# Two fp16 parts of h from one accumulating multiply instead of a scan and an accumulating multiply

**Profile.** One profiled execution on the slowest core, in us unless ns is written; L12 is line 12 of the kernel. 1 busy time (PEld: TensorE's weight loads), 2 busy tenths in 40 slices (PEclk: granted clock), 3 DMA queues, 4 the chain that ended last, 5 costly groups with the idle time before them and its releaser, 6 DMA issues.

```text
span 2870.0 us, 80376 instructions
## 1 busy us (share of the span) xinstructions
PE 2429.5 (85%) x27014; PEld 1276.4 (44%) x27014; DVE 1863.8 (65%) x15066; ACT 1445.5 (50%) x8454; POOL 31.5 (1%) x34
## 2 busy tenths in 40 slices
PE   4989878888888888888888888888888888888887
PEld 4764465444444444444444444444444444444443
DVE  5557687666666666666666666666666666666666
ACT  4432135555555555555555555555555555555554
POOL 0000031000000000000000000000000000000000
PEclk9999989999999999999999999999999999999999
DMA  6010000000000000000000000000000000000000
GB/s 242 17 37 0 0 1 7 2 2 2 2 2 2 2 2 2 2 2 2 2 2 2 2 2 2 2 2 2 2 2 2 2 2 2 2 2 2 2 2 16
DMA packets 12882, 27.68 MB, mean 10 GB/s; under 512 B 1971, under 2 KB 9654, under 8 KB 10422
## 3 DMA queue, kind: packets, MB, share of 16 engines
q1 hardware_dynamic: 10406, 22.02, 2.2%
q10 hardware_dynamic: 2064, 0.55, 0.1%
HBM read 21.52 MB, written 1.05 MB: 8 GB/s over the span
## 4 chain that ended last, share of the span: by engine, by line
ACT 42%; PE 32%; DVE 16%; issue 9%; DMA 1%; SPq 0%; DVEq 0%; ACTq 0%
ACT work L641 25%; PE psum L473 15%; DVE work L951 12%; ACT work L632 12%; ACT psum L634 5%; PE psum L477 5%; PE psum L388 4%; PE psum L332 3%; PE psum L444 2%; PE psum L345 1%; DVE work L866 1%; DMA work<-in_adj_dram 1%; DVE FT L904 1%; PE psum L452 1%; PE psum L368 1%
## 5 line engine op out<-in xcount | busy, mean ns | idle before, releaser
L444 PE MATMUL psum<-MASKT,identity_b 128*128 128x448 bf16 x6076 | 1477.5, 350 | 0.0
L473 PEld LDWEIGHTS psum<-work,MASK 128*128 128x128 f16 x12288 | 598.9, 97 | 1186.0 <-DVE work L951 1171.9
L473 PE MATMUL psum<-work,MASK 128*128 128x1 f16 x12288 | 776.8, 166 | 345.0 <-DVE work L951 343.8
L632 ACT ACTIVATE work<-psum 128x1 f32<-128x1 f32 x2048 | 350.2, 171 | 1120.0 <-PE psum L477 1120.0
L641 ACT ACTIVATE work<-psum,work 128x2 f32<-128x2 f32 x2048 | 721.3, 352 | 2.8 <-issue 2.8
L477 PE MATMUL psum<-work,MASK 128*128 128x1 f16 x6144 | 670.2, 168 | 0.0
L948 DVE TENSOR_SCALAR work<-work 128x1 f32<-128x1 f32 x2048 | 314.1, 153 | 485.8 <-ACT work L636 485.8
L951 DVE TENSOR_TENSOR_SCAN work<-work 128x3 f16<-128x3 f32 x2048 | 340.6, 166 | 294.9 <-ACT work L641 6.0
L444 PEld LDWEIGHTS psum<-MASKT,identity_b 128*128 128x128 bf16 x6076 | 436.0, 95 | 183.1
L477 PEld LDWEIGHTS psum<-work,MASK 128*128 128x128 f16 x6144 | 493.3, 96 | 0.0
L961 DVE SCALAR_TENSOR_TENSOR work<-psum,work 128x1 f32<-128x1 f32 x2048 | 428.1, 209 | 0.0
(11 more groups left out here) (144 smaller groups left out, 1096.0 us busy)
## 6 DMA issues: line engine op xcount, KB each, us to landing
work<-in_adj_dram SPq DMA_DIRECT2D x16, 1024.0 KB, 5.0
work<-in_L_ffn_Wd_dram SPq DMA_DIRECT2D x4, 512.0 KB, 5.9
out_dram<-work SPq DMA_DIRECT2D x4, 256.0 KB, 2.3
work<-in_L_ffn_bd_dram SPq DMA_DIRECT2D x1, 512.0 KB, 6.2
W<-in_L_ffn_W_dram ACTq DMA_DIRECT2D x1, 256.0 KB, 2.8
watt<-in_L_gnn_w_att_dram ACTq DMA_DIRECT2D x2, 64.0 KB, 6.9
work<-in_L_gnn_Wq_dram SPq DMA_DIRECT2D x1, 64.0 KB, 8.2
Wfc<-in_L_gnn_W_fc_dram ACTq DMA_DIRECT2D x1, 64.0 KB, 5.6
```

What stands on the lines that cost most here:

```text
L444: nc.tensor.matmul(bank(b)[:, HALF:CH], identity_b[:], MASKT[:, part % NGATE, 0:CH - HALF], start=False, stop=False, skip_group_check=True)
L473: nc.tensor.matmul(into, Vparts[:, gate, part, :], h_steps[:, q, 2:3], start=False, stop=False, skip_group_check=True)
L632: nc.scalar.activation(sig_i[:, q], bank(NGATE * k)[:, col:col + 1], ACT.Sigmoid, scale=1.0 / SCALE_V).then_inc(i_ready, 1)
```

**Timings so far.**

| What | Number |
| --- | --- |
| time, median of three runs | 2871.23 us |
| span of the profiled execution | 2870.0 us |
| share of the chain of waits: ScalarE, TensorE, VectorE, issue | 42%, 32%, 16%, 9% |
| start of a step's first product to that of the next step, in the timeline at 2000 us | 1.17 us (2001.31 to 2002.48) |
| granted TensorE clock from 400 to 2850 us | 1.00 |
| line 632, sigmoid of one column, mean | 171 ns |
| line 636, sigmoid broadcast to two columns, mean | 173 ns |
| line 958, VectorE multiply of one column, mean | 152 ns |
| line 948, VectorE's negation of o, mean | 153 ns, x2048 |

**Reference program.**

```python
def step(carry, xs):
    h, c = carry
    xi_t, xf_t, xg_t, xo_t = xs          # inputs of all steps: x @ U + b
    i_t = sigmoid(xi_t + h @ V_i)
    f_t = sigmoid(xf_t + h @ V_f)        # reaches no output
    g_t = tanh(xg_t + h @ V_c)
    o_t = sigmoid(xo_t + h @ V_o)
    c_new = h * c + i_t * g_t
    h_new = o_t * tanh(c_new)
    return ((h_new, c_new), h_new)
```

**Patch.** One accumulating multiply of five elements takes the place of the scan and of the three-element accumulating multiply. Its two inputs are the rows (tanh, R, tanh, R, tanh) and (s*o, -1, -o, 1, o), with s = 2^-13 and the rounding constant R = 6144. Its five products are written as fp16, the first of them, s*o*tanh, being h's rounded part; their sum is the remainder. The tanh activation writes three columns instead of two, the sigmoid of o one instead of two, and the instruction that negated o now multiplies o by (s, -1). TensorE waits for h once in a step. The scales of V, U and the biases and the code that prepares them change with this.

```diff
@@ TensorE
                     def gate_sum(gate, summed):
                         into = bank(NGATE * k + gate)[:, col:col + 1]
                         for part in range(1, -1, -1):
-                            nc.tensor.matmul(into, Vparts[:, gate, part, :], h_steps[:, q, 2:3],
+                            nc.tensor.matmul(into, Vparts[:, gate, part, :], h_high[:, q, 0:1],
                                              start=False, stop=False, skip_group_check=True)
-                        if gate == 0:
-                            pe.wait_ge(low_ready, t + 1)
                         nc.tensor.matmul(into, Vlow[:, gate, :], h_low[:, q:q + 1],
                                          start=False, stop=True, skip_group_check=True).then_inc(summed, 1)
@@ ScalarE
-                    nc.scalar.activation(Z[:, t % 2, 3:8:4], bank(NGATE * k + 2)[:, col:col + 1].to_broadcast([P, 2]),
-                                         ACT.Sigmoid, scale=1.0 / SCALE_V).then_inc(o_ready, 1)
+                    nc.scalar.activation(OZ[:, t % 2, 4:5], bank(NGATE * k + 2)[:, col:col + 1],
+                                         ACT.Sigmoid, scale=1.0 / SCALE_G).then_inc(o_ready, 1)
 
                     act.wait_ge(g_ready, t + 1)
                     act.wait_ge(hc_ready, t + 1)
-                    nc.scalar.activation(Z[:, t % 2, 0:3:2], bank(6 + t % 2)[:, 0:1].to_broadcast([P, 2]), ACT.Tanh,
+                    nc.scalar.activation(TZ[:, t % 2, 0:5:2], bank(6 + t % 2)[:, 0:1].to_broadcast([P, 3]), ACT.Tanh,
                                          bias=hc[:, q], scale=sig_i[:, q]).then_inc(tanh_ready, 1)
@@ VectorE
                 dve.wait_ge(o_ready, t + 1)
-                v.tensor_scalar(z[:, 5:6], z[:, 3:4], -1.0, None, ALU.mult).then_inc(o_negated, 1)
+                v.tensor_tensor(oz[:, 0:3:2], oz[:, 4:5].to_broadcast([P, 2]), factors, ALU.mult).then_inc(o_scaled, 1)
 
                 dve.wait_ge(tanh_ready, t + 1)
-                v.tensor_tensor_scan(h_steps[:, 1 - t % 2, 0:3], z[:, 2:5], rounding, 1.0,
-                                     ALU.mult, ALU.add).then_inc(h_ready, 1)
-
-                dve.wait_ge(o_negated, t + 1)
-                with nc.allow_low_precision(reason="summed in float32; the remainder goes to TensorE in fp16, as h's rounded part does"):
-                    v.tensor_tensor_reduce(h_sums, z[:, 0:3], z[:, 5:8], SCALE_L, -ROUND_H * SCALE_L,
-                                           ALU.mult, ALU.add, h_low[:, r]).then_inc(low_ready, 1)
-                v.tensor_tensor(h, z[:, 2:3], z[:, 3:4], ALU.mult).then_inc(state_ready, 1)
+                dve.wait_ge(o_scaled, t + 1)
+                with nc.allow_low_precision(reason="h's rounded part and its remainder both go to TensorE in fp16"):
+                    v.tensor_tensor_reduce(h_high[:, 1 - t % 2, 0:5], tz, oz, 1.0, 0.0,
+                                           ALU.mult, ALU.add, h_low[:, r]).then_inc(h_ready, 1)
+                v.tensor_tensor(h, tz[:, 4:5], oz[:, 4:5], ALU.mult).then_inc(state_ready, 1)
```

More of the change, by code:

```diff
@@ L28 @@
 ROUND_H = 1.5 * 2.0 ** 12
[L29 to L32, removed]
+SCALE_H = 2.0 ** -13
+SCALE_V = 2.0 ** 3
+SCALE_G = SCALE_V * SCALE_H
 FP16_MAX = 65504.0
@@ L146, in build_program @@
         h_low = region(SMALL + 6, 1).bitcast(FP16)
[L147 to L153, removed]
+        factors = region(SMALL + 8, 2)
+        h_high = region(SMALL + 14, 6).bitcast(FP16).rearrange("p (q s) -> p q s", q=2)
+        TZ = region(SMALL + 24, 10, "p (q s) -> p q s", q=2)
+        OZ = region(SMALL + 36, 10, "p (q s) -> p q s", q=2)
         result = region(3 * N, N, "p (c t d) -> p c t d", c=NCH, t=TPC)
@@ L206, in build_program @@
         i_ready, g_ready, o_ready, tanh_ready = sem("i_ready"), sem("g_ready"), sem("o_ready"), sem("tanh_ready")
-        o_negated, h_ready, low_ready = sem("o_negated"), sem("h_ready"), sem("low_ready")
+        o_scaled, h_ready = sem("o_scaled"), sem("h_ready")
         state_ready, hc_ready = sem("state_ready"), sem("hc_ready")
@@ L631, in _ @@
                     act.wait_ge(i_summed, t + 1)
-                    nc.scalar.activation(sig_i[:, q], bank(NGATE * k)[:, col:col + 1], ACT.Sigmoid, scale=1.0 / SCALE_V).then_inc(i_ready, 1)
+                    nc.scalar.activation(sig_i[:, q], bank(NGATE * k)[:, col:col + 1], ACT.Sigmoid, scale=1.0 / SCALE_G).then_inc(i_ready, 1)
                     act.wait_ge(g_summed, t + 1)
-                    nc.scalar.activation(bank(6 + t % 2)[:, 0:1], bank(NGATE * k + 1)[:, col:col + 1], ACT.Tanh, scale=1.0 / SCALE_V).then_inc(g_ready, 1)
+                    nc.scalar.activation(bank(6 + t % 2)[:, 0:1], bank(NGATE * k + 1)[:, col:col + 1], ACT.Tanh, scale=1.0 / SCALE_G).then_inc(g_ready, 1)
                     act.wait_ge(o_summed, t + 1)
-                    nc.scalar.activation(Z[:, t % 2, 3:8:4], bank(NGATE * k + 2)[:, col:col + 1].to_broadcast([P, 2]),
-                                         ACT.Sigmoid, scale=1.0 / SCALE_V).then_inc(o_ready, 1)
+                    nc.scalar.activation(OZ[:, t % 2, 4:5], bank(NGATE * k + 2)[:, col:col + 1],
+                                         ACT.Sigmoid, scale=1.0 / SCALE_G).then_inc(o_ready, 1)
                     act.wait_ge(g_ready, t + 1)
                     act.wait_ge(hc_ready, t + 1)
-                    nc.scalar.activation(Z[:, t % 2, 0:3:2], bank(6 + t % 2)[:, 0:1].to_broadcast([P, 2]), ACT.Tanh,
+                    nc.scalar.activation(TZ[:, t % 2, 0:5:2], bank(6 + t % 2)[:, 0:1].to_broadcast([P, 3]), ACT.Tanh,
                                          bias=hc[:, q], scale=sig_i[:, q]).then_inc(tanh_ready, 1)
@@ L916, in _ @@
             dve.wait_ge(rec_loaded, 16 * 3 * NGATE)
[L919 to L923, removed]
+            chain.step(v.tensor_scalar(Vres, V, SCALE_V, FP16_MAX, ALU.mult, ALU.min))
@@ L924, in _ @@
+            chain.step(v.tensor_scalar(Vres, Vres, -FP16_MAX, None, ALU.max))
             chain.step(v.tensor_copy(Vparts[:, :, 0, :], Vres))
+            chain.step(v.tensor_scalar(Vlow, Vres, SCALE_H, None, ALU.mult))
             chain.step(v.tensor_tensor(Vres, Vres, Vparts[:, :, 0, :], ALU.subtract))
             chain.step(v.tensor_copy(Vparts[:, :, 1, :], Vres))
-            chain.step(v.tensor_scalar(Vres, V, SCALE_V / SCALE_L, FP16_MAX, ALU.mult, ALU.min))
-            chain.step(v.tensor_scalar(Vlow, Vres, -FP16_MAX, None, ALU.max))
@@ L929, in _ @@
-            chain.step(v.tensor_scalar(gate_bias, gate_bias, SCALE_V, None, ALU.mult))
-            v.tensor_scalar(U, U, SCALE_V, None, ALU.mult).then_inc(rec_start, 1)
+            chain.step(v.tensor_scalar(gate_bias, gate_bias, SCALE_G, None, ALU.mult))
+            v.tensor_scalar(U, U, SCALE_G, None, ALU.mult).then_inc(rec_start, 1)
             close_graph(s, weigh_sums_1, 1)
             layernorm(range(NT - TPC, NT))
-            for part, value in ((Z[:, :, 1:2], ROUND_H), (Z[:, :, 6:7], 1.0),
-                                (rounding, 0.0)):
+            for part, value in ((TZ[:, :, 1:4:2], ROUND_H), (OZ[:, :, 1:2], -1.0), (OZ[:, :, 3:4], 1.0),
+                                (factors[:, 0:1], SCALE_H), (factors[:, 1:2], -1.0), (h_high[:, 0, 0:1], 0.0)):
@@ L937, in _ @@
                 chain.step(v.memset(part, value))
-            chain.step(v.memset(rounding[:, 1:2], ROUND_H))
-            chain.step(v.tensor_scalar(rounding[:, 2:3], v_pow, -ROUND_H, None, ALU.mult))
-            chain.step(v.tensor_copy(Z[:, :, 4:5], v_pow.unsqueeze(1).to_broadcast([P, 2, 1])))
             v.memset(hc[:, 0:1], 0.0).then_inc(hc_ready, 1)
-            v.memset(h_steps[:, 0, 2:3], 0.0).then_inc(h_ready, 1)
-            v.memset(h_low[:, 0:1], 0.0).then_inc(low_ready, 1)
+            v.memset(h_low[:, 0:1], 0.0).then_inc(h_ready, 1)
@@ L944, in _ @@
             for t in range(N):
-                z, q, r = Z[:, t % 2, :], slice(t % 2, t % 2 + 1), slice(1 - t % 2, 2 - t % 2)
-                h = HH[:, t:t + 1]
+                q, r = slice(t % 2, t % 2 + 1), slice(1 - t % 2, 2 - t % 2)
+                tz, oz, h = TZ[:, t % 2, :], OZ[:, t % 2, :], HH[:, t:t + 1]
                 dve.wait_ge(o_ready, t + 1)
-                v.tensor_scalar(z[:, 5:6], z[:, 3:4], -1.0, None, ALU.mult).then_inc(o_negated, 1)
+                v.tensor_tensor(oz[:, 0:3:2], oz[:, 4:5].to_broadcast([P, 2]), factors, ALU.mult).then_inc(o_scaled, 1)
```

**Estimate beforehand.** The recurrence was taken to bound the kernel, with only the stretch from tanh(c) to the end of gate i's sum counting. The terms summed as 2871 - 45 + 8 = 2834 us, range 2806 to 2874 us.

**Effect.** Run time stayed within half a per cent, down by 0.15%.

The changed kernel takes 2868.14 us (median of 20 runs, 2864.04 to 2873.47) against 2873.44 us for the kernel before, measured beside it (20 runs). The ratio is 0.9985, with a 95% interval of 0.9978 to 0.9992: 5 us faster, out of the 37 us that were forecast.

A forecast was written before the change was run, and what follows sets the result against it.

The forecast's parts named there:

- the second wait should cost nothing: Ahead of the accumulating multiply: a second wait adds no time, since the two-wait tanh shows 2.8 us of issue in 2048 steps.
- a slower dispatch of the multiply: VectorE dispatches the multiply only after the tanh wait: 0.03 us a step, 61 us, ending at 2895 us; slower had chance 0.16.
- the first three loads keep their spacing: TensorE's loads in gate i are spaced by their start after idle time, not the remainder: near 2875 us; no separate chance.
- the remainder, not the scan, released gate i's sum: In gate i, the third product's load waits for the remainder; ending that wait saves 0.022 us a step, 45 us.
- the first product would be released about when it was before: Multiply takes the scan's slot, ending at 2001.25 against 2001.26; extra tanh and multiply elements add 4 ns a step, 8 us.
- 2391 us of recurrence: The recurrence's share of the kernel: 2048 steps of 1.17 us, said to make 2391 of 2871 us.

**Why the prediction was wrong.**

**The main cause.** The forecast was 37 us faster, and 5 us came (2873.44 to 2868.14). What is missing went into the second wait ahead of the accumulating multiply. The multiply needs tanh and the scaled o, and the wait for the scaled o became an instruction of its own on VectorE, one in each of the 2048 steps: a lone wait. With both conditions on one semaphore the same change takes 2840.16 us, 0.9882 of the kernel before (35.5 us off its 2875.63 in that session), near the forecast; with the second wait carried by a memset it takes 2839.84 us. Both are 28 us below the changed kernel. The traces, in which the recurrence is 29 us shorter, put 18.2 us of this into 64 steps that are 0.21 to 0.37 us longer than the usual one, and 11 us into 5.4 ns of each usual step.

**The step that failed** is the sentence that the second wait should cost nothing, because the tanh with two waits shows only 2.8 us of idle time in its 2048 runs. That sum was read as a small cost spread over all steps, but the steps are not alike. Asked by line, the trace of the kernel before puts it into 16 of them, and the timeline shows one, held 0.17 us with all that it needs at hand:

```profile
L641 ACT ACTIVATE work<-psum,work x2048: 352/352/353, 471.0 to 2862.9; 128x2 f32<-128x2 f32 x187
...
  issue: 2.8, 16
```

```profile
478.21 0.35 ACT L641 ACTIVATE work<-psum,work 128x2 f32<-128x2 f32 x1 [0.17 <-issue]
```

These 16 long steps, about 0.23 us each, are in every version of the kernel. ScalarE has 5 instructions in a step, its own lone wait among them, so in 128 steps five blocks of 128 instructions end, and only one of the five ends just behind the lone wait. On VectorE five instructions of a step follow the lone wait; a block that ends ahead of one of the first four makes the step longer, and with 7 instructions in a step that is four of seven blocks. The clue was in the row; its cost on another engine was not the cost here.

**How the cost arises.** With a lone wait put into the kernel before, and nothing else, it took 2912.39 us, 1.32% more, held 128 times at the same instruction, once for each 128 instructions of VectorE. With the wait on a working instruction in the same place of the block, nothing was held. So in these runs a crossing from one block of 128 instructions to the next is hidden unless a lone wait stands shortly ahead of it. The trace of the changed kernel also shows when the held instruction starts: 0.44 us after the end of the lone wait when it is the first behind it, and 0.49, 0.52, 0.56 and 0.59 us after it when it is the second to the fifth, each time within 0.02 us; in the kernel before with the lone wait put in, the second starts after 0.47 us. This fits a delay that runs from the lone wait on, a little longer for each instruction between, and not from the engine's work; no run moved the lone wait against tanh to test it. That the sequencer (the part that takes the instructions in order and hands them to the engine) otherwise runs ahead and crosses while the engine still works or waits fits all these runs, but none of them shows the sequencer itself.

The Trainium skill, "Runtime: NRT & Kernel Launch", section "Instruction fetch mechanics", says that each engine is refilled with code in 16 KiB blocks of 256 instructions and that crossing a boundary is mostly hidden. Here the blocks on VectorE have 128 instructions (the holds lie at multiples of 128, and the kernel with 2048 instructions fewer moved 186 packets of instructions instead of 202), and the crossing was hidden on VectorE in the kernel before, but cost 0.21 to 0.37 us a time behind a lone wait. The Trainium skill, "Perfetto Trace Analysis", section "Identifying Dependency Chains", says that separate semaphore instructions may be inserted ahead of an instruction that waits on several engines. The trace agrees: the program has 80371 instructions with the lone wait and 78323 with the joint semaphore, and the kernel before has 82424 with a lone wait put in and 80376 without, 2048 apart each time.

**The rivals that were named.** One was a slower dispatch of the multiply, 0.03 us in every step and 61 us in all. The direction was right and the mechanism only in part: the usual step lost 5.4 ns, and the rest sat in 64 steps. Of the 5.4 ns, 2.8 lie where this rival put its cost, between tanh's end and the multiply's start (35.9 ns against 33.1 with the joint semaphore). A lone wait put into the kernel before left the usual step at 1166.7 ns, so why it costs the changed kernel 5.4 ns per step stays open. The other rival, that the first three loads keep their spacing and the time stays near 2875 us, did not come: the third load moved from 0.07 to 0.05 us behind the first.

**The other terms.** That the remainder, not the scan, released gate i's sum was right, and rather undersized: from the start of gate i's first product to the end of its third the mean of the usual steps fell from 254.4 to 226.6 ns with the joint semaphore (226.9 in the changed kernel), 27.8 ns against the forecast 22. That the first product would be released about when it was before was off: with the joint semaphore it starts 619.0 ns after tanh's start, before 608.4, so 10.6 ns later where 4 were put down. In this, the accumulator read starts 12 ns later behind the multiply (90 against 78), and cutting two of the five elements won 2 of them; tanh takes 2.5 ns more and the multiply starts 1 ns later after its end. From the products' end to the sigmoid's start it took 0.6 ns more. Together -27.8 + 10.6 + 0.6 = -16.6 ns, and the usual step indeed fell by 16.7, to 1150.0 ns: 34 us, where these terms were forecast at 37. That they came so near is partly luck, since the saving was put 5.8 ns too low and the cost 6.6 ns too low. (The prediction's 2391 us of recurrence is right as the trace has it, but 2048 times the 1.17 us that it names would be 2396; nothing hangs on it.)

**What to carry to other kernels.**

Count the semaphores that an instruction on the critical ring waits for: a second one may become a lone wait, and in a long unrolled loop like this one that can lay bare the crossings between blocks of code, at places set by the number of instructions in a step. Let two producers count on one semaphore, where the order of the work makes the sum unambiguous, or put the second wait on an instruction with slack. And before a small mean of idle time is taken as "costs nothing", look at how many times it occurred and for how long: 2.8 us in 16 places told of an event, not of a small cost per step.

**What the runs showed of the hardware.**

VectorE's accumulating multiply with five fp16 products takes 168 ns, and with three 165; with three fp32 products it took 152 in the kernel before. The read of its accumulator starts 88 to 90 ns behind the fp16 forms and 78 behind the fp32 one. A memset of 59 ns a step on VectorE, behind the scaled o and before tanh's end, cost nothing that can be measured (2839.84 against 2840.16 us). Where a block of 128 instructions ended behind a wait that is an instruction of its own, the tanh on ScalarE started 0.23 us late, and the held instruction on VectorE 0.31 to 0.35 us late (0.10 us for the fifth behind the wait). Such a wait takes 21 ns in VectorE's queue, and in the changed kernel it is the wait named last, for the scaled o, that was split off.
